# Vision tower on eight cores: the last 64 outputs of the dense down projection as pairs of column tiles, and the squares behind the third projection

## The chip, the cores and the metric

The kernel is one program that runs on all 8 cores of one Trainium2 chip; each core works on two of sixteen images and no core talks to another. The metric is the device time of the slowest core in microseconds (us), as the median over runs. The profile is one execution of the program, taken on its slowest core.

## What is computed

A tower of blocks on 65 tokens of 192 channels (an 8 by 8 grid of patches and a class token). The change lies in the second block, a T5 style encoder with four layers (`_L0_ffn_ref` of the reference, cut here):

```python
for i in range(L):                                   # L = 4
    nx = t5_layer_norm(h, ln1[i])                    # w * x * rsqrt(mean(x*x) + eps)
    q, k, v = nx @ attn_q[i], nx @ attn_k[i], nx @ attn_v[i]     # 192 -> 768, 12 heads of 64
    attn = softmax(q k^T + bias)
    h = h + (attn v) @ attn_o[i]                     # 768 -> 192
    nx = t5_layer_norm(h, ln2[i])
    y = relu(nx @ ffn_wi[i]) @ ffn_wo[i]             # 192 -> 768 -> 192
    if i in (1, 3):
        y = y + moe_ffn(nx, ...)                     # 8 experts, the best 2 per token
    h = h + y
```

Layers 0 and 2 are called dense here, layers 1 and 3 MoE layers. Before the four layers stand a patch embedding and an attention block, behind them another attention block and a feed-forward block with routed experts; these are not touched.

## The kernel before

All data are float32 and lie transposed: channels on partitions, the T = 130 tokens of a core's two images along the free axis. The 192 channels are held as chunk 0 (channels 0 to 127) and chunk 1 (the last 64 channels, stored twice, on partitions 0 to 63 and 64 to 127). So `uT` (the residual stream), `ug` (the stream times the gain of the next norm) and `sq` (the squares of `uT`) all have the shape 128 x 2 x 130.

The kernel is written out by hand, engine by engine; each engine runs its list in order, and counting semaphores hold them together. `wait(engine, count, step, n)` waits for the n-th signal of a step. No scheduler moves anything. TensorE writes to eight PSUM banks, `bank[:, b, :]`.

In the program a product of one weight tile with 130 columns is one call of `mm` (L1231). In the profile it is two MATMUL and two LDWEIGHTS instructions, so "x24" is 12 products.

A dense layer ends with the down projection, 768 to 192. `whole(2, wf, x, ...)` makes chunk 0 from 6 products with 128x128 weights, in bank 2. `whole(3, wc, x, ...)` makes chunk 1 in bank 3, again from 6 products with 128x128 weights: `wc` is a load of its own that holds the last 64 columns of the weights twice side by side, so both halves of the partitions get the result at once. A MoE layer makes chunk 1 another way: `chunk1` (L1246 and on) uses 128x64 weights and writes the even terms to partitions 0 to 63 and the odd terms to 64 to 127. VectorE then copies the bank to `half_y` (`copy_halves`), and one product with the constant `halves` adds the two halves and gives the sum to all 128 partitions (`add_halves`).

VectorE adds the result to the stream in `residual(layer, 1, c, src)`, once for each chunk: in a dense layer it first multiplies by `rstd` (`y_scaled`), then makes `ug` (signal `n_ug`) and adds to `uT` (signal `n_u`); for chunk 0 `ug` comes first. ScalarE squares `uT` into `sq` (signal `n_sq`), TensorE sums the squares over the channels (`squares`, 2 products, signal `n_ms`), ScalarE makes `rstd` with Ln and Exp (signal `n_rs`), and `rows_to_columns` turns it (2 products).

The head of the next layer on TensorE is 12 products of the q and k projections on chunk 0 (`project0`, 3 at a time, banks 0, 1, 2, 3) and 12 on chunk 1 with 64-row weights that run in pairs (`project1_both`). Bank 2 and bank 3 still hold the down projection until VectorE has read them, which is why the third and the fourth `project0` wait.

Weights come from HBM into a ring of 20 slots. SyncE issues the loads in the order of `LOADS`; the load for a slot waits for the last use of what lies in it (`last_use`).

Of the kernel before, what the change touches and what calls it, by code (L numbers as in the profile page):

```python
# [26 lines left out]
T = IMAGES * N  # L27
# [7 lines left out]
F, FC = 768, 6  # L35
FH = FC // 2
HB = HEADS // 2
LAYERS, E = 4, 8
EPS5, EPS6 = 1e-5, 1e-6
MOE_LAYERS = (1, 3)  # L40
# [33 lines left out]
for _l in range(LAYERS):  # L74
    LOADS += [f"{_m}{_l}" for _m in ("q", "k", "v")] + ["a_o"] * (_l == 0) + [f"{_m}{_l}" for _m in ("o", "oc", "wi", "wf")]
    if _l in MOE_LAYERS:
        for _g in range(E // 2 + 1):
            LOADS += [f"w1_{_l}_{_e}" for _e in range(2 * _g, min(2 * _g + 2, E))]
            LOADS += [f"w2_{_l}_{_e}" for _e in range(2 * _g - 2, 2 * _g) if _e >= 0]
    else:  # L80
        LOADS += [f"wc{_l}"]
# [9 lines left out]
HALVED = {name: k for k, name in enumerate([*(f"f{_l}" for _l in MOE_LAYERS), "r"])}  # L91
# [49 lines left out]
def vit_tower(nc, a, out):  # L141
    ctx = ExitStack()
    with ctx:
# [236 lines left out]
        def last_use(k):  # L380
# [13 lines left out]
            if name[:2] == "wc":  # L394
                return y_1.sem, y_1.at(OUTS[f"f{name[-1]}"], 1)
            if name[:2] == "wf":
                layer = int(name[2])
                if layer in MOE_LAYERS:
                    return f_dn.sem, f_dn.at(MOE_LAYERS.index(layer), 1)
                return y_0.sem, y_0.at(OUTS[f"f{layer}"], 1)  # L400
# [39 lines left out]
        def _(sp):  # L440
# [14 lines left out]
            def sources(name, slot):  # L455

                whose = name.replace("oc", "o").replace("wc", "wf")
# [36 lines left out]
                if name[0] != "o" and name not in [f"w{x}{l}" for x in "fc" for l in range(LAYERS) if l not in MOE_LAYERS]:  # L494
                    return [(slot[:, 0:n], w[:, 0:n])]
# [377 lines left out]
        def _(dve):  # L873
# [98 lines left out]
            def residual(layer, which, c, src):  # L972
# [8 lines left out]
                def add():  # L981
                    dve.tensor_tensor(uT[:, c, :], uT[:, c, :], src, ALU.add).then_inc(n_u.sem, 1)  # L982
# [10 lines left out]
                if not c:  # L993
                    add()
# [34 lines left out]
            for layer in range(LAYERS):  # L1029
# [76 lines left out]
                for c in range(2) if layer < LAYERS - 1 else (1, 0):  # L1106
                    if moe and layer < LAYERS - 1 and c:
                        copy_halves(f"f{layer}", 2)
                    wait(dve, (y_0, y_1)[c], OUTS[f"f{layer}"], 1)
                    residual(layer, 1, c, bank[:, 2 + c, 0:T])  # L1110
                    if layer == LAYERS - 1:

                        wait(dve, n_u, layer, 4 - c)
                        dve.tensor_scalar(y_scaled[:, c, :], uT[:, c, :], vecs("ln_f", c), None, ALU.mult).then_inc(f_z, 1)
# [114 lines left out]
        def _(pe):  # L1229
# [241 lines left out]
            for layer in range(LAYERS):  # L1471
# [5 lines left out]
                if layer and layer - 1 == MOE_LAYERS[0]:  # L1477
                    add_halves(f"f{layer - 1}", 2)
                project0(wk, ug, 1, 0)
                squares(layer, 0)  # L1480
                if layer:

                    wait(pe, n_u, layer - 1, 4)
                project0(wq, ug, 2, 1)
                wait(pe, n_ug, layer, 2)
                project0(wk, ug, 3, 1)
                rows_to_columns(layer)
                project1_both(wk, ug, 1, k_full, 2)
# [66 lines left out]
                if layer not in MOE_LAYERS:  # L1555
                    wf, wc, x = loaded(pe, f"wf{layer}"), loaded(pe, f"wc{layer}"), hid[:, 0]
                    wait(pe, f_ev0, layer, 1)
                    whole(2, wf, x, 0, FH)
                    wait(pe, f_ev1, layer, 1)
                    whole(2, wf, x, FH, FH).then_inc(y_0.sem, 1)  # L1560
                    whole(3, wc, x, 0, FC).then_inc(y_1.sem, 1)
                    continue
# [410 lines left out]
```

## Time and profile before

| | us |
|---|---|
| median of 3 runs | 266.94 |
| lowest of them | 266.62 |
| the profiled execution, its time | 268.35 |
| its span, from the first to the last instruction on the slowest core (core 0) | 266.6 |
| spans of the eight cores | 262.5 to 266.6 |
| TensorE busy, of the span | 253.1 |
| VectorE / ScalarE / GpSimd busy | 105.4 / 100.3 / 54.2 |

The profiled execution's own time is 1.75 us over its span and 1.41 us over the median of the runs. In this trace layer 0 of the encoder lies at 32.8 to 58.9 us, layer 1 at 58.9 to 123.7, layer 2 at 123.7 to 150.4 and layer 3 at 150.4 to 215.3. PE stands for TensorE, PEld for its weight loads, DVE for VectorE, ACT for ScalarE, POOL for GpSimd, SP for SyncE; "issue" is time in which an engine waited for nothing that the profile shows.

### The profile page before, as it was taken

What the parts mean: (1) busy time and instruction counts of PE and PEld (TensorE: products, weight loads), DVE (VectorE), ACT (ScalarE), POOL (GpSimd) and SP (SyncE); (2) the same over time, 40 slices, a digit from 0 to 9 for tenths busy, and PEclk for the clock granted to TensorE, in tenths of its full rate; (3) what the DMA queues carried; (4) which work ended last, traced back from release to release, by engine and by line L of the source; (5) the groups of instructions that cost most, each with busy time, mean ns of one, the idle gap of its engine ahead of it and who ended that gap; (6) DMA issues with size and microseconds to landing.
All of it is one profiled execution on the core that took longest, in us unless ns stands there. A gap on an engine that the chain in (4) does not pass through costs nothing.

```text
span 266.6 us, 7519 instructions; the slowest of 8 cores (262.5 to 266.6 us)
## 1 busy us (share of the span) xinstructions
PE 253.1 (95%) x2826; PEld 215.3 (81%) x2826; DVE 105.4 (40%) x273; ACT 100.3 (38%) x256; POOL 54.2 (20%) x76
## 2 busy tenths in 40 slices
PE   7898999999889999999999999999999999999984
PEld 7787985887478889998668966989999986668974
DVE  2335237533634240222463356351222157672351
ACT  2235035523452450140273327332223145673350
POOL 7100215011401060331131113003332530001100
PEclk9999799999999999999999999999999999999999
DMA  6985999999998189889541963333490000000000
GB/s 139 266 252 93 218 217 248 253 328 307 328 352 239 62 215 282 224 244 281 211 144 55 320 216 128 79 103 88 90 309 0 2 0 1 4 2 2 2 0 16
DMA packets 29586, 42.14 MB, mean 158 GB/s; under 512 B 13840, under 2 KB 21648, under 8 KB 29552
## 3 DMA queue, kind: packets, MB, share of 16 engines
q1 hardware_dynamic: 29408, 41.47, 53.5%
q8 instruction: 23, 0.38, 0.6%
q10 hardware_dynamic: 144, 0.20, 0.2%
q14 instruction: 11, 0.09, 0.1%
HBM read 41.56 MB, written 0.10 MB: 156 GB/s over the span
## 4 chain that ended last, share of the span: by engine, by line
PE 87%; issue 4%; DMA 3%; ACT 3%; DVE 2%; SPq 0%; POOL 0%; DVEq 0%; ACTq 0%; POOLq 0%
PE bank L1231 82%; PE bank L1443 3%; DMA ring<-in_weights 3%; PE bank L1723 2%; ACT big L866 1%; ACT big L716 0%; ACT big L830 0%; DVE xc L1126 0%; DVE xn L921 0%; ACT kz L703 0%; ACT rstd L645 0%; DVE mx L1153 0%; ACT rstd L647 0%; DVE hT L1225 0%; PE bank L1630 0%
## 5 line engine op out<-in xcount | busy, mean ns | idle before, releaser
L1231 PE MATMUL bank<-big,ring 128*128 128x130 f32 (+1 forms) x644 | 66.9, 281 | 1.6 <-issue 0.8
L1231 PEld LDWEIGHTS bank<-big,ring 128*128 128x128 f32 (+1 forms) x644 | 60.7, 171 | 6.2 <-issue 4.2
L1231 PE MATMUL bank<-xn,ring 128*128 128x130 f32 (+1 forms) x384 | 36.3, 280 | 0.8 <-DVE xn L921 0.8
L1231 PEld LDWEIGHTS bank<-xn,ring 128*128 128x128 f32 (+1 forms) x384 | 33.7, 189 | 2.7 <-issue 1.2
L607 POOL TENSOR_TENSOR big<-big 128x390 f32<-128x390 f32 x16 | 18.1, 1151 | 59.9 <-ACT big L804 30.0
L1231 PE MATMUL bank<-ug,ring 128*128 128x130 f32 (+1 forms) x288 | 29.1, 281 | 0.2 <-DVE ug L933 0.2
L1103 DVE TENSOR_TENSOR big<-big 128x390 f32<-128x390 f32 x16 | 11.7, 731 | 42.0 <-ACT big L804 33.7
L1231 PEld LDWEIGHTS bank<-ug,ring 128*128 128x128 f32 (+1 forms) x288 | 25.9, 189 | 1.9 <-issue 1.2
L804 ACT ACTIVATE big<-bank 128x390 f32<-128x390 f32 x32 | 13.5, 500 | 34.0 <-PE bank L1231 34.0
L1231 PE MATMUL bank<-ring,ug 128*65 128x384 f32 (+1 forms) x64 | 20.3, 501 | 1.2 <-issue 1.2
L588 POOL TENSOR_TENSOR big<-big,mx 65x390 f32<-65x390 f32 x16 | 13.3, 834 | 28.5 <-DVE mx L1006 28.5
L1231 PE MATMUL bank<-mean_of 128*128 128x128 f32 x98 | 15.9, 319 | 2.3 <-DVE mean_half L883 1.6
L569 POOL TENSOR_SCALAR ug_next<-uT,vec 128x130 f32<-128x130 f32 x14 | 8.4, 615 | 47.3 <-DVE ug L992 42.0
L1231 PEld LDWEIGHTS bank<-mean_of 128*128 128x128 f32 x98 | 14.6, 230 | 2.5 <-issue 2.4
L727 ACT ACTIVATE sq<-uT 128x130 f32<-128x130 f32 x16 | 5.0, 312 | 30.3 <-DVE uT L982 29.9
L1231 PE MATMUL bank<-big,v 128*64 128x65 f32 (+2 forms) x384 | 15.9, 221 | 0.0
L1231 PEld LDWEIGHTS bank<-big,v 128*64 128x64 f32 (+2 forms) x384 | 14.2, 123 | 1.3
L743 ACT ACTIVATE big<-big 65x390 f32<-65x390 f32 x16 | 8.4, 528 | 16.2 <-POOL big L588 16.2
L1044 DVE COPY big<-bank 65x390 f32<-65x390 f32 x16 | 8.9, 558 | 9.7 <-PE bank L1443 9.7
L1231 PEld LDWEIGHTS bank<-kz,qT 64*65 64x65 f32 x192 | 6.8, 134 | 7.2 <-issue 7.2
L1231 PE MATMUL bank<-xc,ring 128*128 128x130 f32 (+2 forms) x112 | 11.3, 282 | 0.5 <-DVE xc L1126 0.3
L1231 PE MATMUL bank<-big,ones 128*64 128x195 f32 (+3 forms) x104 | 10.9, 320 | 0.4
(198 smaller groups left out, 320.8 us busy)
## 6 DMA issues: line engine op xcount, KB each, us to landing
ring<-in_weights SPq DMA_DIRECT2D x50, 576.0 KB, 7.3
ring<-in_weights SPq DMA_DIRECT2D x19, 384.0 KB, 5.5
ring<-in_weights SPq DMA_DIRECT2D x2, 288.0 KB, 7.2
ring<-in_weights SPq DMA_DIRECT2D x4, 128.0 KB, 4.0
ring<-in_weights SPq DMA_DIRECT2D x1, 480.0 KB, 6.8
ring<-in_weights SPq DMA_DIRECT2D x10, 48.0 KB, 4.0
ring<-in_weights SPq DMA_DIRECT2D x7, 64.0 KB, 3.7
ring<-in_weights SPq DMA_DIRECT2D x1, 292.0 KB, 2.8
```

What stands on the lines that cost most here:

```text
L569: pool.tensor_scalar(ug_next[:, c, :], uT[:, c, :], vecs(gain, 2 * layer + c), None, ALU.mult).then_inc(n_next.sem, 1)
L588: return pool.tensor_tensor(p, p, x[:, i, h * HB:(h + 1) * HB].unsqueeze(2).broadcast_to([N, HB, N]), op)
L607: pool.tensor_tensor(x, x, over(cwb[:, e, :], FH), ALU.mult).then_inc(e_mulp.sem, 1)
L727: act.activation(sq[:, c, :], uT[:, c, :], ACT.Square).then_inc(n_sq.sem, 1)
L743: act.activation(P[:, h, i, :], P[:, h, i, :], ACT.Exp).then_inc(p_exp.sem, 1)
L804: act.activation(hid[:, slot(e), s * FH:(s + 1) * FH, :], chunks(bank[:, (0, 4)[e % 2] + s], FH), ACT.Gelu).then_inc(e_act.sem, 1)
L866: act.activation(r2[:, p, 0:n, :], chunks(bank[:, p], n), ACT.Relu).then_inc(r_rel, 1)
L1044: dve.tensor_copy(PT[0:N, h, i, :], bank[0:N, u, 0:HB * N]).then_inc(pt_ev.sem, 1)
L1103: dve.tensor_tensor(x, x, over(cwb[:, e, :], FH), ALU.mult).then_inc(e_muld.sem, 1)
L1231: return pe.matmul(dst, lhs, rhs, start=start, stop=stop)
L1443: last = pe.transpose(bank[0:N, u, k * N:(k + 1) * N], P[:, h, i, k * N:(k + 1) * N], ident[0:N, 0:N])
L1723: last = pe.transpose(bank[0:SCH, transposed_bank(u), k:k + N], bP[:, i, s + x, t * SCH:(t + 1) * SCH], ident[0:N, 0:N])
```

## The change

In the dense layers chunk 1 of the down projection is now made with `chunk1`, from the same load of weights as chunk 0, and added up with `add_halves`, as in the MoE layers. The `wc` load goes away, and the `wf` load of a dense layer becomes the whole matrix, 576 KB in one run of 4608 bytes for each partition, where there were two loads of 384 KB, cut to runs of 512 and 256 bytes. In all layers but the last, `copy_halves` now stands inside `residual` for chunk 0, behind `ug` and ahead of the addition to `uT`; `add_halves` stands behind the first `project0` of the next layer; the third `project0` waits for the third `n_u` in place of the fourth and stands ahead of `squares`; and `rows_to_columns` stands between the two `project1_both`.

```diff
     else:
-        LOADS += [f"wc{_l}"]
...
-HALVED = {name: k for k, name in enumerate([*(f"f{_l}" for _l in MOE_LAYERS), "r"])}
+HALVED = {name: k for k, name in enumerate([*(f"f{_l}" for _l in range(LAYERS)), "r"])}
...
-                return y_0.sem, y_0.at(OUTS[f"f{layer}"], 1)
+                return y_half.sem, y_half.at(HALVED[f"f{layer}"], 1)
...
-                if name[0] != "o" and name not in [f"w{x}{l}" for x in "fc" for l in range(LAYERS) if l not in MOE_LAYERS]:
+                if name[0] != "o":
                     return [(slot[:, 0:n], w[:, 0:n])]
...
                 if not c:
+                    if between:
+                        between()
                     add()
...
-                    if moe and layer < LAYERS - 1 and c:
-                        copy_halves(f"f{layer}", 2)
                     wait(dve, (y_0, y_1)[c], OUTS[f"f{layer}"], 1)
-                    residual(layer, 1, c, bank[:, 2 + c, 0:T])
+                    residual(layer, 1, c, bank[:, 2 + c, 0:T], (lambda: copy_halves(f"f{layer}", 2)) if layer < LAYERS - 1 else None)
...
                 project0(wq, ug, 0, 0)
-                if layer and layer - 1 == MOE_LAYERS[0]:
+                if layer:
                     add_halves(f"f{layer - 1}", 2)
                 project0(wk, ug, 1, 0)
+                if layer:
+                    wait(pe, n_u, layer - 1, 3)
+                project0(wq, ug, 2, 1)
                 squares(layer, 0)
-                if layer:
-                    wait(pe, n_u, layer - 1, 4)
-                project0(wq, ug, 2, 1)
                 wait(pe, n_ug, layer, 2)
                 project0(wk, ug, 3, 1)
+                project1_both(wk, ug, 1, k_full, 2)
                 rows_to_columns(layer)
-                project1_both(wk, ug, 1, k_full, 2)
                 project1_both(wq, ug, 0, q_full, 2)
...
-                    wf, wc, x = loaded(pe, f"wf{layer}"), loaded(pe, f"wc{layer}"), hid[:, 0]
+                    terms = blocks(loaded(pe, f"wf{layer}"), hid[:, 0], FC)
                     wait(pe, f_ev0, layer, 1)
-                    whole(2, wf, x, 0, FH)
+                    chunk0(2, terms[:FH], stop=False)
                     wait(pe, f_ev1, layer, 1)
-                    whole(2, wf, x, FH, FH).then_inc(y_0.sem, 1)
-                    whole(3, wc, x, 0, FC).then_inc(y_1.sem, 1)
+                    chunk0(2, terms[FH:], start=False).then_inc(y_0.sem, 1)
+                    chunk1(2, terms).then_inc(y_half.sem, 1)
```

In the rows of the program's order that follow, `bank` is PSUM, `big` holds the hidden activations, `ring` the weights, `cst` the constant `halves` (or, beside `rstd`, the identity). TensorE, from the down projection of dense layer 0 to the head of layer 1, before:

```order
L1231 MATMUL bank<-big,ring 128x130 x8
L1231 MATMUL bank<-ug,ring 128x130 [waits s_w12,n_ug,s_w13]
L1231 MATMUL bank<-ug,ring 128x130 x5
L1231 MATMUL bank<-sq,mean_of 128x130 [waits n_sq]
L1231 MATMUL bank<-sq,mean_half 128x130
L1231 MATMUL bank<-ug,ring 128x130 [waits n_u]
L1231 MATMUL bank<-ug,ring 128x130 x2
L1231 MATMUL bank<-ug,ring 128x130 [waits n_ug]
L1231 MATMUL bank<-ug,ring 128x130 x2
L1231 MATMUL bank<-cst,rstd 65x1 [waits n_rs]
L1231 MATMUL bank<-cst,rstd 65x1
L1231 MATMUL bank<-ug,ring 128x130 x12
```

The same stretch of TensorE now:

```order
L1227 MATMUL bank<-big,ring 64x130 x6
L1227 MATMUL bank<-ug,ring 128x130 [waits s_w11,n_ug,s_w12]
L1227 MATMUL bank<-ug,ring 128x130 x2
L1227 MATMUL bank<-half_y,cst 128x130 [waits y_copy]
L1227 MATMUL bank<-ug,ring 128x130 x3
L1227 MATMUL bank<-ug,ring 128x130 [waits n_u]
L1227 MATMUL bank<-ug,ring 128x130 x2
L1227 MATMUL bank<-sq,mean_of 128x130 [waits n_sq]
L1227 MATMUL bank<-sq,mean_half 128x130
L1227 MATMUL bank<-ug,ring 128x130 [waits n_ug]
L1227 MATMUL bank<-ug,ring 128x130 x8
L1227 MATMUL bank<-cst,rstd 65x1 [waits n_rs]
```

Six full products at the end of the down projection became six half-width ones, one product with `halves` came in, 9 of the 12 `project0` products now stand ahead of the wait for the squares where 6 stood, and the turning of `rstd` moved behind the k half of `project1_both` (which is in the x8). At the head of layers 2 and 3 the rows are the same.

VectorE, the residual addition at the end of dense layer 0, before:

```order
L978 TENSOR_TENSOR y_scaled<-bank,rstd 128x130 [waits y_0,n_rs]
L992 SCALAR_TENSOR_TENSOR ug<-y_scaled,vec,ug_next 128x130 [waits v_step,n_next]
L982 TENSOR_TENSOR uT<-uT,y_scaled 128x130
L978 TENSOR_TENSOR y_scaled<-bank,rstd 128x130 [waits y_1,n_rs]
L982 TENSOR_TENSOR uT<-uT,y_scaled 128x130 [waits v_step,n_next]
```

and now:

```order
L974 TENSOR_TENSOR y_scaled<-bank,rstd 128x130 [waits y_0,n_rs]
L988 SCALAR_TENSOR_TENSOR ug<-y_scaled,vec,ug_next 128x130 [waits v_step,n_next]
L936 COPY half_y<-bank 128x130 [waits y_half]
L978 TENSOR_TENSOR uT<-uT,y_scaled 128x130
L974 TENSOR_TENSOR y_scaled<-bank,rstd 128x130 [waits y_1,n_rs]
```

The copy of the halves stands between the two uses of chunk 0, and `y_1`, for which chunk 1 waits, is now signalled by the product with `halves` in the next layer's head.

## Rows read from the trace of the kernel before

**Rows 1.** The page: busy time of the engines, and the chain that ended last.

```profile
PE 253.1 (95%) x2826; PEld 215.3 (81%) x2826; DVE 105.4 (40%) x273; ACT 100.3 (38%) x256; POOL 54.2 (20%) x76
PE 87%; issue 4%; DMA 3%; ACT 3%; DVE 2%; SPq 0%; POOL 0%; DVEq 0%; ACTq 0%; POOLq 0%
```

**Rows 2.** Timeline, layer 2's down projection to layer 3's head: start, length, engine, operation.

```profile
147.56 2.92 PE L1231 MATMUL bank<-big,ring 128*128 128x130 f32 x24
149.31 0.29 DVE L978 TENSOR_TENSOR y_scaled<-bank,rstd 128x130 f32<-128x130 f32 x1 [1.78 <-PE bank L1231]
149.78 0.35 DVE L992 SCALAR_TENSOR_TENSOR ug<-y_scaled,vec,ug_next 128x130 f32<-128x130 f32 x1 [0.17 <-DVE y_scaled L978]
150.38 1.58 PE L1231 MATMUL bank<-ug,ring 128*128 128x130 f32 x12
150.65 0.29 DVE L978 TENSOR_TENSOR y_scaled<-bank,rstd 128x130 f32<-128x130 f32 x1 [0.32 <-PE bank L1231]
151.96 0.46 PE L1231 MATMUL bank<-sq,mean_of 128*128 128x130 f32 x2
152.49 1.50 PE L1231 MATMUL bank<-ug,ring 128*128 128x130 f32 x12
153.21 0.31 ACT L647 ACTIVATE rstd<-rstd 128x130 f32<-128x130 f32 x1
153.83 0.34 PE L1231 MATMUL bank<-cst,rstd 128*65 128x1 f32 x4
154.10 1.61 PE L1231 MATMUL bank<-ug,ring 64*128 64x130 f32 x24
155.64 0.86 PE L1231 MATMUL bank<-ring,ug 128*65 128x384 f32 x2
```

**Rows 3.** Timeline, end of MoE layer 1 and head of layer 2.

```profile
123.69 0.94 PE L1231 MATMUL bank<-ug,ring 128*128 128x130 f32 x6
123.87 0.29 DVE L940 COPY half_y<-bank 128x130 f32<-128x130 f32 x1 [0.87 <-PE bank L1231]
124.46 0.39 PE L1231 MATMUL bank<-half_y,cst 128*128 128x130 f32 x2
124.68 0.83 PE L1231 MATMUL bank<-ug,ring 128*128 128x130 f32 x6
125.02 0.29 DVE L982 TENSOR_TENSOR uT<-uT,bank 128x130 f32<-128x130 f32 x1 [0.86 <-PE bank L1231]
125.86 0.46 PE L1231 MATMUL bank<-sq,mean_of 128*128 128x130 f32 x2 [0.35 <-ACT sq L727]
```

**Rows 4.** Timeline of PE in layer 1: a pair of experts down (half width first), the next up.

```profile
97.99 4.43 PE L1231 MATMUL bank<-big,ring 128*64 128x130 f32 x48
102.26 4.38 PE L1231 MATMUL bank<-xn,ring 128*128 128x130 f32 x48
```

**Rows 5.** Timeline, layer 2's attention output: VectorE makes ug, PE starts on it.

```profile
143.88 0.35 DVE L992 SCALAR_TENSOR_TENSOR ug<-bank,vec,ug_next 128x130 f32<-128x130 f32 x1 [1.23 <-PE bank L1231]
144.38 2.45 PE L1231 MATMUL bank<-ug,ring 128*128 128x130 f32 x24
```

**Rows 6.** The critical chain of core 0 in order of time: start, us, what.

```profile
56.07 11.16 PE bank L1231 x120
67.23 1.18 issue
...
78.06 0.80 issue
```

**Rows 7.** The same chain on core 5.

```profile
74.94 1.36 issue
```

**Rows 8.** The page: transfers of instructions, by queue (packets, MB, share of 16 engines).

```profile
q8 instruction: 23, 0.38, 0.6%
```

**Rows 9.** Two stretches: PE, PEld, DVE, ACT, POOL busy; clock, DMA share, GB/s.

```profile
30.00:45.00 15.00, 14.79 (x156) 10.88 (x155) 7.60 (x17) 5.33 (x14) 5.11 (x6) 1.00 0.96 243
65.00:80.00 15.00, 12.92 (x167) 9.11 (x167) 7.93 (x16) 6.88 (x17) 3.33 (x4) 1.00 0.98 337
```

More of the change, by code:

```diff
@@ L79 @@
             LOADS += [f"w2_{_l}_{_e}" for _e in range(2 * _g - 2, 2 * _g) if _e >= 0]
-    else:
-        LOADS += [f"wc{_l}"]
 LOADS += ["b_sc", "b_k", "b_q", "b_o", "shared"] + [f"pair{_p}" for _p in range(E // 2)]
@@ L393, in last_use @@
                 return y.sem, y.at(OUTS["o" + name[-1]], 1)
-            if name[:2] == "wc":
-                return y_1.sem, y_1.at(OUTS[f"f{name[-1]}"], 1)
             if name[:2] == "wf":
@@ L455, in sources @@
             def sources(name, slot):
-                whose = name.replace("oc", "o").replace("wc", "wf")
+                whose = name.replace("oc", "o")
                 w, n = a["weights"][ENTRY[whose]], ENTRIES[ENTRY[whose]][1]
@@ L969, in _, with residual @@
             ln_block(1)
-            def residual(layer, which, c, src):
+            def residual(layer, which, c, src, between=None):
                 n = 2 * which + c + 1
```

## The prediction, made before the changed kernel ran

> **What bounds the kernel now.** I read the page first, the chain of work that ended last second, and then the timeline around the four places where one layer passes to the next. The page shows TensorE busy 253.1 of 266.6 us and the chain lying 87% on it; VectorE and ScalarE are at 40% and 38% [rows 1]. So what counts is TensorE's list: each product that goes or comes, and each place where it stands still. The average hides one thing. Between two layers there is a short loop TensorE, VectorE, ScalarE, TensorE, and what the change is worth is decided by that loop and not by the count of products.
>
> **Unit prices.** Six full products (x12) go from 152.49 to 153.83 [rows 2]: 1.34/6 = 0.223 us for each. Twelve 64-row products that run in pairs go from 154.10 to 155.64: 0.128 each; the two short products ahead of them take 0.27. After an idle moment the first products are slower: three products and the idle start take 123.69 to 124.46, 0.77 for 0.67 [rows 3], so 0.10 for a restart; twelve took 2.82 from 147.56 to 150.38 for 2.68, so 0.14 there. The half-width products with 64 columns, which the change puts in, already run in the MoE layers: 12 of them and 12 full ones take 97.99 to 102.26, 4.27 us [rows 4]; less 12 x 0.223 = 2.68, that is 1.59/12 = 0.13 each. Between VectorE's start on `ug` and TensorE's start on it lie 0.50 us (143.88 to 144.38) [rows 5].
>
> The Trainium skill, TensorEngine Tiling (Array Packing), Theoretical Speedup and Key Properties, gives up to 2x for 64 columns and a drain at a switch of tiling mode. By its 2x a half-width product would be an estimated 0.11 us and six of them 0.67; the trace has 0.13 with the switches in it, and the trace's number is used below.
>
> **Dense layer to next layer (layers 0 to 1 and 2 to 3).** I time it from the start of the down projection, S = 147.56 [rows 2].
> Before: the 12 products end at S+2.82 and the next layer starts at once (150.38). `ug` of chunk 0 was ready in time: VectorE started on it at S+2.22, and S+2.22+0.50 = S+2.72 is ahead of S+2.82. The squares start at S+4.40 (151.96), the projections of the head end at S+8.08 (155.64).
> After:
> - Chunk 0 is unchanged, 0.14+6x0.223 = 1.48; six half-width products add 6x0.13 = 0.79; TensorE is free at S+2.27, 0.55 earlier.
> - But `ug` still comes at S+2.72. TensorE waits 0.45 us. Of the 0.55 saved only 0.10 is left, and the restart takes it back.
> - First projection: 0.77, to S+3.49. VectorE's copy of the halves takes 0.29 [rows 3]; it stands behind `ug` and would start some 0.3 after it, so it is done near S+2.8 and `add_halves` does not wait for it.
> - `add_halves` starts at S+3.49, takes 0.22. In layer 1 VectorE reads its result 0.56 after its start (124.46 to 125.02) [rows 3], here at S+4.05. Before, VectorE read chunk 1 at S+3.09 (150.65). This is the wait that the change adds: chunk 1 is 0.96 later, since its last product stands behind `ug` and a projection.
> - From that read to the start of the squares it was 151.96-150.65 = 1.31, so the squares can start at S+5.36, 0.96 later than before. TensorE meanwhile has six products, from S+3.71 to S+5.05, and idles 0.31. Without the third `project0` moved up it would idle 0.98; that move hides two thirds.
> - Squares with restart 0.53 (151.96 to 152.49), three products 0.67, six paired ones 0.77: S+7.33. `rstd` is ready 153.52-151.96 = 1.56 after the squares start, at S+6.92, so its turning does not wait. Turning 0.27, six paired products 0.77: S+8.37.
> So S+8.37 against S+8.08: **+0.29 us** for each of the two, +0.58. The bound below: if VectorE's results never bound, -0.55+0.22 = -0.33 each. The bound above: 0.98-0.31 = 0.67 more for each if the third projection got stuck too.
> Behind the head nothing gets worse: the scores wait for k and q, which end the same list; k is now evicted earlier.
>
> **MoE layer 1 to layer 2.** `add_halves` was here already. TensorE runs out at 124.68+0.67 = 125.35 and waits for the squares until 125.86 [rows 3]: 0.51, plus the restart of 0.10. After, the third `project0` (0.67) fills that time, and its wait for the third `n_u` is met: VectorE adds chunk 0 right behind its copy at 123.87, near 124.2 to 124.5. Squares start at 126.02. Twelve full products, two of the squares and the pairs are the same work, so the head ends **0.61 us earlier**. What would take the cover away is a copy that comes late; it waits for the half-width products that end just before 123.69.
>
> **Head of layer 0.** The squares' input is there from the start, so the order changes nothing but the time of `rstd`: it comes three products (0.67) later, and its use is now six paired products (0.77) later. Zero.
>
> **Sum on TensorE:** +0.58-0.61 = -0.03 us. The profiled execution would go from 268.35 to 268.3.
>
> **Loads.** TensorE waits for no weights in these layers, so two loads fewer are worth nothing as such. But the transfers matter in another way. On core 0 TensorE stands for 1.18 us at 67.23 and 0.80 at 78.06 with nothing to wait for [rows 6], on core 5 for 1.36 at 74.94 [rows 7]; the chain of core 1 has no such piece. Those of core 0 lie where the DMA engines are 0.98 busy [rows 9]. From 56.07 to 67.23 lie 120 matmuls [rows 6], with as many weight loads and some waits some 256 instructions, and the instruction queue brought 0.38 MB in 23 packets, 16.5 KB each [rows 8]. So I take these gaps for instruction blocks that come late behind the weights. In bytes the change takes 2 x 384 - 576 = 192 KB off each dense layer. At the 243 GB/s of the stretch with cut-up loads and the 337 GB/s of the one with whole loads [rows 9], 2 x 0.393 MB take 3.2 us and 0.59 MB take 1.75: the early queue ends up to 1.5 us sooner. Against it, every later load is issued one slot sooner, 576 KB more in the queue. The stalls of core 0, 1.98 in this execution, can go or grow. Their share in an ordinary run is less, as the median lies 1.41 under the profiled time: about 0.6. I take 0.2 us off for them.
>
> The Trainium skill, Runtime: NRT & Kernel Launch, Instruction fetch mechanics, says that engines refill in blocks of 16 KiB, 256 instructions, and that the cost is mostly hidden. The size agrees with rows 6 and 8. The "mostly hidden" does not hold on cores 0 and 5 here; by it the loads would be worth 0 and the sum would stay at 266.9.
>
> **The number.** 266.94-0.03-0.2 = **266.7 us**, chance 0.56.
>
> **Rivals.**
> - *The VectorE loop does not bind* (0.13). If `ug` reaches TensorE sooner than 0.50, all of 2 x (-0.33) and -0.61 stays: -1.27, 265.7. For it speaks that the margin before was only 0.10; against it that the wait of 0.45 comes from three starts in rows 2 and one in rows 5.
> - *Instruction blocks come later* (0.15). The loads are one slot ahead, so a block can queue behind 576 KB more, and the few added instructions move each block border. One more stall of core 5's size on the slowest core gives 266.9+1.36 = 268.3, **slower** than before. It decides when the queue is still full at the border, from about 50 to 80 us.
> - *The early stalls go* (0.10): -0.6 more, 266.1.
> - *The column pairs do not run together* (0.03). A half-width product then costs 0.223 and the step ends at S+2.82: the 0.45 us of waiting takes up nearly all of it, +0.1 each, 267.1. So even then the time would hardly tell it; the timeline would.
> - Something that none of these has (0.03).
>
> **Range and chances.** About 2% (5.3 us) is what a measurement of this kernel can tell from no change, and no case above comes near it: four stalls of 1.36 would be needed. The range takes in the first two rivals and a little for the size of the stalls: 265.3 to 268.2. Faster by over 2%: 0.02, within 2%: 0.95, slower: 0.03.
>
> **What would show each step.** In the changed kernel's timeline: six half-width products of 0.13 behind the first six in layers 0 and 2; TensorE idle some 0.45 us ahead of the first projection of layers 1 and 3, and 0.3 ahead of their squares; no idle time ahead of layer 2's squares, and its head 0.6 shorter; the heads of layers 1 and 3, from the start of the down projection, 8.4 us. It would be wrong if the pieces called issue between 55 and 80 us grew or went on the slowest core, or if layer 2's copy of the halves held up the third projection.

## The result, and the profile after

| us | before | after |
|---|---|---|
| median of the runs side by side (17 of each) | 266.72 | 267.65 |
| the profiled execution, its time | 268.35 | 267.41 |
| span of the slowest core, and of all cores | 266.6 (262.5 to 266.6) | 265.9 (265.0 to 265.9) |
| median over the runs of the middle core's span (of the eight spans of a run, their median) | 263.6 | 265.35 |

The ratio after to before is 1.0037, 95% interval 1.0021 to 1.0052: the change makes the kernel 0.9 us **slower**. The median of before holds two runs near 300 us in a slower state of the chip; the ratio leaves them out. The middle core's 263.6 for before is that of its runs beside the experiments, 263.5 to 263.65. The prediction was 266.7, slightly faster; the time lies in its range (265.3 to 268.2), but it moved the other way.

The two profiled executions say the opposite, 268.35 and 267.41. The third row of the table says why: in before the cores differ by 4.1 us, and in the profiled run core 0 happened to have two stalls, places where TensorE stands with nothing to wait for [rows 6]; in after they differ by 0.9 us, and all of them are late. So something was added that every core pays, and something that single cores paid went away.

The page of after, busy times, chain and packets, to be held against [rows 1]:

```profile
PE 253.5 (95%) x2830; PEld 214.3 (81%) x2830; DVE 105.6 (40%) x275; ACT 100.4 (38%) x256; POOL 54.2 (20%) x76
PE 88%; issue 4%; DVE 3%; ACT 3%; DVEq 0%; POOL 0%; ACTq 0%; POOLq 0%
DMA packets 25202, 41.74 MB, mean 157 GB/s; under 512 B 10736, under 2 KB 17008, under 8 KB 25168
```

The engines do the same work as before to 0.4 us, and there are 4384 packets fewer than the 29586 of before. So the loss lies in the order of the work and its waits. Timeline of after on core 7, layer 2's down projection to layer 3's head (start, length, engine, operation, idle time before it), against [rows 2]:

```profile
145.31 2.40 PE L1227 MATMUL bank<-big,ring 128*128 128x130 f32 x24
147.54 0.35 DVE L988 SCALAR_TENSOR_TENSOR ug<-y_scaled,vec,ug_next 128x130 f32<-128x130 f32 x1 [0.17 <-DVE y_scaled L974]
148.14 0.91 PE L1227 MATMUL bank<-ug,ring 128*128 128x130 f32 x6 [0.43 <-DVE ug L988]
148.89 0.39 PE L1227 MATMUL bank<-half_y,cst 128*128 128x130 f32 x2
149.45 0.29 DVE L974 TENSOR_TENSOR y_scaled<-bank,rstd 128x130 f32<-128x130 f32 x1 [1.13 <-PE bank L1227]
150.27 0.29 DVE L978 TENSOR_TENSOR uT<-uT,y_scaled 128x130 f32<-128x130 f32 x1 [0.52 <-DVE y_scaled L974]
151.11 0.46 PE L1227 MATMUL bank<-sq,mean_of 128*128 128x130 f32 x2 [0.50 <-ACT sq L723]
151.63 1.70 PE L1227 MATMUL bank<-ug,ring 128*128 128x130 f32 x18
153.27 0.40 PE L1227 MATMUL bank<-cst,rstd 128*65 128x1 f32 x4
153.59 0.94 PE L1227 MATMUL bank<-ug,ring 64*128 64x130 f32 x12
154.46 0.86 PE L1227 MATMUL bank<-ring,ug 128*65 128x384 f32 x2
```

Counted from S = 145.31 the head ends at S+9.15; it was S+8.08 before and S+8.37 was predicted. Two things stand out. First, VectorE idles 0.52 between `y_scaled` and the addition to `uT`, although both are its own; in the same place of layer 0 it idles 0.17. The head of layer 1 behind it, on the same core:

```profile
55.15 2.40 PE L1227 MATMUL bank<-big,ring 128*128 128x130 f32 x24
59.75 0.29 DVE L978 TENSOR_TENSOR uT<-uT,y_scaled 128x130 f32<-128x130 f32 x1 [0.17 <-DVE y_scaled L974]
60.59 0.46 PE L1227 MATMUL bank<-sq,mean_of 128*128 128x130 f32 x2
61.12 1.70 PE L1227 MATMUL bank<-ug,ring 128*128 128x130 f32 x18
62.75 0.40 PE L1227 MATMUL bank<-cst,rstd 128*65 128x1 f32 x4
63.08 0.94 PE L1227 MATMUL bank<-ug,ring 64*128 64x130 f32 x12
63.95 0.86 PE L1227 MATMUL bank<-ring,ug 128*65 128x384 f32 x2
```

Second, the list is slow around the turning of `rstd`: three full and six paired products, which were priced 0.67+0.77 = 1.44, take 61.12 to 62.75, 1.63; the turning takes 0.33 for 0.27, the last six 0.87 (to 63.95) for 0.77. Layer 1's head (S = 55.15) ends at S+8.80 on this core and on core 3, at S+8.71 or S+8.72 on the six others; before it was S+8.09 to S+8.12. Layer 3's was the same on all eight cores, to 0.01, before and after.

End of MoE layer 1 and head of layer 2 in after, against [rows 3]:

```profile
121.68 0.94 PE L1227 MATMUL bank<-ug,ring 128*128 128x130 f32 x6
122.45 0.39 PE L1227 MATMUL bank<-half_y,cst 128*128 128x130 f32 x2
122.68 1.50 PE L1227 MATMUL bank<-ug,ring 128*128 128x130 f32 x12
124.02 0.39 PE L1227 MATMUL bank<-sq,mean_of 128*128 128x130 f32 x2
126.10 0.40 PE L1227 MATMUL bank<-cst,rstd 128*65 128x1 f32 x4
127.30 0.86 PE L1227 MATMUL bank<-ring,ug 128*65 128x384 f32 x2
```

The idle time ahead of the squares is gone, as predicted, but the head takes 5.62 (121.68 to 127.30), for 5.85 before and 5.24 predicted. Layer 0's head went from 5.02 to 5.36. The chain of core 7, its pieces called issue of 0.3 us and more between 50 and 170 us:

```profile
81.48 0.40 issue
...
149.87 0.40 issue
```

On the other cores too these two stand, at 80.7 to 81.5 and 149.1 to 149.9; in before no core has either. The longer pieces between 55 and 80 us are gone: after has none over 0.37 on any core. The second is VectorE's pause shown above. The first is VectorE ahead of `xn` in MoE layer 1; before (core 1) and after (core 7):

```profile
79.93 0.50 DVE L921 TENSOR_TENSOR xn<-ug,rstd 128x130 f32<-128x130 f32 x2 [2.02 <-ACT rstd L647]
```

```profile
81.89 0.50 DVE L917 TENSOR_TENSOR xn<-ug,rstd 128x130 f32<-128x130 f32 x2 [2.37 <-ACT rstd L643]
```

The idle time reads 2.01 or 2.02 on all eight cores of before and 2.37 on all eight of after.

The heads of the four layers, after less before, are +0.35, +0.61, -0.23 and +1.06 us (medians of the eight cores), +1.8 together, with 0.36 more ahead of `xn`. The middle core is 1.75 later.

### The profile page after: what moved, and what is told of

Its sections match the earlier page's. It is cut to its first block, busy times and chain, and to the rows that moved or that the text cites. A ratio compares the mean times of both kernels' runs of the same rounds, so it can differ in the third digit from the quotient of the medians.

```text
span 265.9 us, 7527 instructions; the slowest of 8 cores (265.0 to 265.9 us)
## 1 busy us (share of the span) xinstructions
PE 253.5 (95%) x2830; PEld 214.3 (81%) x2830; DVE 105.6 (40%) x275; ACT 100.4 (38%) x256; POOL 54.2 (20%) x76
## 2 busy tenths in 40 slices
DMA packets 25202, 41.74 MB, mean 157 GB/s; under 512 B 10736, under 2 KB 17008, under 8 KB 25168
## 4 chain that ended last, share of the span: by engine, by line
PE 88%; issue 4%; DVE 3%; ACT 3%; DVEq 0%; POOL 0%; ACTq 0%; POOLq 0%
PE bank L1227 83%; PE bank L1439 3%; PE bank L1719 2%; ACT big L862 1%; DVE y_scaled L974 0%; ACT big L712 0%; ACT big L826 0%; DVE xc L1122 0%; ACT big L661 0%; ACT kz L699 0%; DVE xn L917 0%; ACT rstd L641 0%; DVE ug L988 0%; DVE mx L1149 0%; ACT rstd L643 0%
## 5 line engine op out<-in xcount | busy, mean ns | idle before, releaser
L1227 PE MATMUL bank<-big,ring 128*128 128x130 f32 (+1 forms) x644 | 65.8, 282 | 0.5 <-DVE big L1217 0.4
L1227 PEld LDWEIGHTS bank<-big,ring 128*128 128x128 f32 (+1 forms) x644 | 59.4, 170 | 5.3 <-issue 2.9
L1227 PE MATMUL bank<-ug,ring 128*128 128x130 f32 (+1 forms) x288 | 30.2, 284 | 1.1 <-DVE ug L988 0.9
L997 DVE SCALAR_TENSOR_TENSOR big<-bank,rcol,bias 65x390 f32<-65x390 f32 x16 | 9.8, 613 | 5.6 <-PE bank L1227 5.6
```

The lines of the kernel that those rows point to most:

```text
L997: dve.scalar_tensor_tensor(P[:, h, i, :].rearrange("p (k x) -> p k x", k=2), bank[0:N, 2 * (u % 2):2 * (u % 2) + 2, 0:FH * N], rcol[:, i:i ...
L1227: return pe.matmul(dst, lhs, rhs, start=start, stop=stop)
```

## The experiments

All times below are medians and all ratios are against the kernel before, run beside them. "Middle core" is the median of the eight spans, and of that the median over the runs; it is steadier than the slowest core's and 263.5 to 263.65 for before. The runs were made in several rounds, not all on one chip, so two experiments of different rounds are compared by their ratios to before.

**The turning of `rstd` put back behind both pairs, from after.**

```diff
                 project1_both(wk, ug, 1, k_full, 2)
-                rows_to_columns(layer)
                 project1_both(wq, ug, 0, q_full, 2)
+                rows_to_columns(layer)
```

ScalarE's copy of the turned columns moves behind its evictions of q as well.

> The changed kernel, with the turning of rstd (rows_to_columns, full height) moved from between the two project1_both (64-row weights, in pairs) to behind both, and ScalarE's copy of its result behind its evictions of q. What the switch theory expects: TensorE pays for going from full height to half height and back, three switches where one was; in the trace after, the six k products, the turning and the six q products take some 2.16 us where they took 1.81 before, in all four layers. Behind both they should take 1.81 again, 0.35 less in each head, 1.4 less in all on every core. What the loop theory expects (the loss is in the wait for ug, for the added halves and for the squares alone): those 2.16 stay or go over into a wait for the scores, and the time stays within 0.2 of the changed kernel.

Measured: 266.24, ratio 0.9985 (0.9965 to 1.0006); middle core 263.95, so 1.4 us under after by both. Layer 2's head on core 3:

```profile
120.43 0.94 PE L1224 MATMUL bank<-ug,ring 128*128 128x130 f32 x6
...
123.22 2.37 PE L1224 MATMUL bank<-ug,ring 128*128 128x130 f32 x30
125.78 0.84 PE L1224 MATMUL bank<-ring,ug 128*65 128x384 f32 x2
```

Three full and twelve paired products and the turning now take 2.56 (123.22 to 125.78), and the head 5.35 for 5.62 in after. That is 0.27 less, and it is 0.26 to 0.28 less in each of the four heads, 1.1 us in all, where 0.35 and 1.4 were expected: behind both pairs the turning costs 0.08 more than ahead of both (layer 0's head 5.10 for before's 5.01). The median fell by the 1.4 all the same. The 0.3 us between is not seen in the heads and lies within the intervals.

**That move alone, made in the kernel before.**

```diff
-                rows_to_columns(layer)
                 project1_both(wk, ug, 1, k_full, 2)
+                rows_to_columns(layer)
                 project1_both(wq, ug, 0, q_full, 2)
```

> The kernel before with one edit: the turning of rstd between the two project1_both and not ahead of them, as in the changed kernel. Nothing waits for it here. Switch theory: 0.35 us more in each of the four heads, 1.4 us more on every core. Loop theory: no change beyond 0.1 us in each head, since the products are the same and no wait is near.

Measured: 267.55, ratio 1.0047 (1.0031 to 1.0064); middle core 264.73, +1.1. Layer 3's head, core 5, against the last rows of [rows 2]:

```profile
150.44 2.37 PE L1231 MATMUL bank<-ug,ring 128*128 128x130 f32 x24
152.75 0.40 PE L1231 MATMUL bank<-cst,rstd 128*65 128x1 f32 x4
153.07 0.94 PE L1231 MATMUL bank<-ug,ring 64*128 64x130 f32 x12
153.94 0.86 PE L1231 MATMUL bank<-ring,ug 128*65 128x384 f32 x2
```

From the first of them to the last it is 3.50; before, 152.49 to 155.64, 3.15. All four heads are 0.35 longer on all eight cores, 1.4 together, without anything else of the change; the time and the middle core show 1.1 of it. In the old order TensorE changes its tile height once after the squares (128 rows down to 64), with the turning still ahead of it; in this order three times (down, up for the turning, down again).

The Trainium skill, TensorEngine Tiling (Array Packing), Key Properties, says that changing the tiling mode drains the array. The trace agrees with a cost at each change: two more changes cost 0.35 us, 0.17 each if both cost the same.

**VectorE's list moved by four waits, in after.** Four waits on a semaphore that has long been reached stand at the end of VectorE's first attention block, ahead of the four layers.

```diff
             dve.wait_ge(t_bev, 2)
+            for _ in range(4):
+                dve.wait_ge(t_bev, 2)
```

> The changed kernel with four more waits on VectorE, ahead of the first encoder layer, on a semaphore that has long been reached. In the trace after, VectorE stands 0.40 us for nothing on every core ahead of xn in layer 1 and between y_scaled and the addition to uT at the end of layer 2; from the list of its instructions, these places are about 125 instructions apart (188 and 313), as are two more at 60 and 437. Block theory: the pause belongs to a border between blocks of instructions, so four more instructions move the code by four against the border, both pauses leave the two critical places and fall into waits, and every core is 0.8 us shorter. Rival: the pauses belong to these instructions and what they wait for; then the four waits change nothing, or cost their own 0.1 to 0.2 us.

Measured: 267.43, ratio 1.0037 (1.0021 to 1.0053), no gain where 0.8 us was expected. But both pauses moved. VectorE at its second addition to `uT` in layer 1, and at the end of layer 2:

```profile
78.91 0.29 DVE L978 TENSOR_TENSOR uT<-uT,bank 128x130 f32<-128x130 f32 x1 [0.48 <-PE bank L1229]
...
149.39 0.29 DVE L974 TENSOR_TENSOR y_scaled<-bank,rstd 128x130 f32<-128x130 f32 x1 [1.48 <-PE bank L1229]
149.85 0.29 DVE L978 TENSOR_TENSOR uT<-uT,y_scaled 128x130 f32<-128x130 f32 x1 [0.17 <-DVE y_scaled L974]
```

The two additions of layer 1 that ran as one piece (0.69 for two in before) now have 0.48 between them, and `xn` has its 2.01 back; at the end of layer 2 the idle time is 1.48 ahead of `y_scaled`, where it was 1.13, and 0.17 behind it, where it was 0.52. The pause hangs on the place in the list and not on the instruction. In after's list of VectorE, waits counted, `xn` of layer 1 is entry 188 and the wait ahead of the late addition is entry 313; four entries earlier is where the pauses went, still inside the loop that TensorE waits for.

**Three such waits in the kernel before, with no other change.**

```diff
             dve.wait_ge(t_bev, 2)
+            for _ in range(3):
+                dve.wait_ge(t_bev, 2)
```

> The kernel before with three waits more on VectorE ahead of the encoder layers, on a semaphore that has long been reached; nothing else. Block theory: the borders of VectorE's list lie at places 188 and 312 to 313; three more instructions bring the waits ahead of xn in layer 1 and the addition to uT at the end of layer 2 onto them, as in the changed kernel, so pauses of 0.40 us appear there and every core is 0.4 to 0.8 us longer, though the work is the same. Rival (the pause belongs to the copy of the halves or to the pairs): no pause, no change.

Measured: 266.86, ratio 1.0028 (1.0011 to 1.0045); middle core 264.27, +0.7. Core 1, VectorE and two pieces of the chain:

```profile
80.34 0.50 DVE L921 TENSOR_TENSOR xn<-ug,rstd 128x130 f32<-128x130 f32 x2 [2.37 <-ACT rstd L647]
```

```profile
79.87 0.41 issue
...
258.49 0.41 issue
```

Three waits that are met make the middle core 0.7 us slower: the pause ahead of `xn` is after's, to the hundredth, with no copy of halves, and a second one comes onto the path near the end, on all eight cores. Half of the expectation missed: at the end of layer 2 the late addition idles 0.17 on every core, as in before. In after that addition stands four entries later than in before, and three waits bring it only three. So the share of that pause in after's loss is read from its timeline and was not made in another kernel.

**The third projection ahead of the squares behind the MoE layer only**, all else as before, the turning left ahead of both pairs.

> The kernel before with the third q and k projection ahead of the squares only at the head of layer 2, behind the MoE layer 1, with a wait for the third n_u; everything else as before, the turning ahead of both pairs. The forecast priced this step at 0.61 us less. If it was right, the head of layer 2, from its first projection to the values, takes 5.24 us where it took 5.85, minus nothing else; if the turning now waits for rstd, which comes 0.67 later against it, up to 0.5 us of this is given back (squares to rstd 1.56, three projections and the squares only 1.12) and the head takes some 5.7.

Measured: 265.97, ratio 0.9987 (0.9969 to 1.0004); the middle core's 263.55 is before's. Core 2:

```profile
123.89 0.83 PE L1231 MATMUL bank<-ug,ring 128*128 128x130 f32 x6
125.07 0.37 PE L1231 MATMUL bank<-cst,rstd 128*65 128x1 f32 x4 [0.34 <-ACT rstd L647]
```

The head takes 5.80 for 5.85, where 5.24, or some 5.7 with a wait for `rstd`, was expected. The wait for the squares goes and one for `rstd` comes: with three products fewer between squares and turning, TensorE is there before ScalarE. So the third projection up front pays only if the turning moves back too. The next run has both.

**The kernel before with two moves: third projection ahead of the squares in all heads, turning behind both pairs.** The doubled weights stay.

```diff
-                squares(layer, 0)
-                    wait(pe, n_u, layer - 1, 4)
+                    wait(pe, n_u, layer - 1, 3)
                 project0(wq, ug, 2, 1)
+                squares(layer, 0)
...
-                rows_to_columns(layer)
                 project1_both(wk, ug, 1, k_full, 2)
                 project1_both(wq, ug, 0, q_full, 2)
+                rows_to_columns(layer)
```

> The kernel before, its dense down projection with the doubled weights kept, with two things of the changed kernel: the third projection ahead of the squares (behind a wait for the third n_u) in every layer, and the turning of rstd behind both project1_both as in e1, ScalarE's copy of it behind the evictions of q. It adds no instruction to any engine. By the unit prices: heads of layers 1 and 3 lose the 0.24 of waiting for the squares and the restart, 0.32 less each; the head of layer 2 goes from 5.85 to 5.26, 0.59 less; 1.2 us less than before on every core, and some 1.6 less than e1, which makes the pairs of column tiles themselves, in the dense layers, the loss. If the pairs are no loss, it ends level with e1.

Measured: **265.2**, ratio 0.9952 (0.9935 to 0.9968); middle core 262.6, -1.0. Layer 3's head, core 2:

```profile
143.89 2.92 PE L1228 MATMUL bank<-big,ring 128*128 128x130 f32 x24
...
149.26 2.37 PE L1228 MATMUL bank<-ug,ring 128*128 128x130 f32 x30
151.82 0.84 PE L1228 MATMUL bank<-ring,ug 128*65 128x384 f32 x2
```

7.93 from the start of the down projection, against 8.08 before and 9.15 after: 0.15 less than before, where 0.32 was expected; layer 2's head 5.34. It beats both kernels, and it has no column pairs in the dense layers. It lies under the first experiment by 0.9 us by the two ratios and by 1.3 on the middle core, where 1.6 was expected; that experiment also has VectorE's pauses and the loads of after, so this is not the price of the pairs alone.

**The change with the old head** (squares ahead of the third projection, turning ahead of both pairs): the pairs, their addition and the loads are left.

> The changed kernel with the head of every layer in the old order: the squares ahead of the third projection, that one behind the fourth n_u, and the turning of rstd ahead of both project1_both. Only the pairs of column tiles, the added halves behind the first projection, VectorE's copy ahead of uT and the loads are left. The forecast said that without the third projection moved up TensorE idles 0.98 us ahead of the squares: from the start of the down projection the heads of layers 1 and 3 should then end at 9.1 to 9.2 us where before they end at 8.1, 2.1 us in all, and the head of layer 2 is again 5.85. With VectorE's two pauses of 0.40, which this kernel has too, every core should be 2.5 to 2.9 us longer than before. If the wait for the halves is no loss, the heads end at 8.1 plus the 0.22 of the added product.

Measured: 268.33, ratio 1.0074 (1.0051 to 1.0096); middle core 265.88, +2.3. Layer 3's squares on core 5, and layer 1's on core 6:

```profile
151.90 0.46 PE L1227 MATMUL bank<-sq,mean_of 128*128 128x130 f32 x2 [1.17 <-ACT sq L723]
```

```profile
59.75 0.46 PE L1227 MATMUL bank<-sq,mean_of 128*128 128x130 f32 x2 [0.81 <-ACT sq L723]
```

1.17 idle with the pause of 0.40 in it, and 0.81 in layer 1's head, where there is none; the prediction said 0.98. The heads of layers 1 and 3 end at 9.04 and 9.47, 0.9 and 1.4 later than before, with the pause of 0.40 in layer 3's, and layer 2's is before's 5.85. So in the old order the pairs lose 0.9 to 1.0 in each dense head. The whole is 2.3 on the middle core, under the 2.5 to 2.9 expected, which left out what the loads give.

**After with the turning put back and `add_halves` ahead of the first projection of layers 1 and 3.**

```diff
                 project0(wq, ug, 0, 0)
-                if layer:
+                if layer - 1 in MOE_LAYERS:
                     add_halves(f"f{layer - 1}", 2)
```

with `add_halves` of the dense layers one line above it.

> e1 (the changed kernel with the turning behind both pairs), and after a dense layer the product that adds the halves stands ahead of the first projection and no longer behind it. TensorE stands idle there anyhow. By the unit prices the copy is done 0.15 to 0.25 us later than ug, so TensorE starts that much later, but chunk 1 reaches VectorE 0.6 earlier and the 0.2 to 0.3 us of waiting ahead of the squares goes; in layer 3's head VectorE's pause of 0.40 is then covered too. Expected 0.1 us less than e1 at layer 1's head and up to 0.5 less at layer 3's. If the wait for chunk 1 does not bind, the later start alone counts: 0.2 us more for each head.

Measured: 265.92, ratio 0.9986 (0.9967 to 1.0005), level with the first experiment's 0.9985; middle core 263.3, 0.65 under it (0.5 with the 0.15 by which before's differ). On core 3:

```profile
147.43 0.46 PE L1224 MATMUL bank<-half_y,cst 128*128 128x130 f32 x2 [0.56 <-DVE half_y L933]
147.72 2.17 PE L1224 MATMUL bank<-ug,ring 128*128 128x130 f32 x18
...
148.88 0.29 DVE L975 TENSOR_TENSOR uT<-uT,y_scaled 128x130 f32<-128x130 f32 x1 [0.52 <-DVE y_scaled L971]
```

VectorE's pause is still there (0.52), but chunk 1 is early enough for it: the nine products cover it. The heads of layers 1 and 3 end at 8.19 and 8.34, for 8.45 and 8.88 in the first experiment and 8.11 and 8.08 before. It is the best form of the column pairs tried, and it can't be told from before.

**The loads of after in the kernel before.** Chunk 1 is made from the whole matrix, with columns 64 to 191 as weights and not the last 64 twice. So half of its partitions hold the wrong channels, and the output is not the reference's.

> The kernel before with the loads of the changed one: no doubled load for chunk 1, and the whole matrix in one load for each dense layer; chunk 1 is made with the same 6 full products from columns 64 to 191 of each block, so partitions 0 to 63 of it hold the wrong channels and the output is not the reference's. Order and number of products and of VectorE's instructions are those of before. Relief theory: the pieces called issue between 55 and 80 us on single cores shrink, the core that is slowest comes nearer to the others and the time of the slowest falls by 0.2 to 0.6 us while the median core stays. If the loads are worth nothing, the ratio is 1.000 within its interval.

Measured: 265.38, ratio 0.9968 (0.9951 to 0.9986); middle core 263.07, -0.5. The longest piece called issue between 50 and 90 us is 0.78, on core 5, and seven cores have none over 0.37; before had 1.18 and 0.80 [rows 6] and 1.36 [rows 7]. The time fell by more than the 0.2 to 0.6 expected, and the middle core, which was to stay, fell too.

**Long runs without column pairs.** The kernel with the two moves, the best so far, with the doubled weights laid out in memory as they are used, so that each partition reads 3072 bytes in one run: 17298 packets for 29586.

> e5 (full products with doubled weights, third projection ahead of the squares, turning behind both pairs) with the weights of the four attention outputs and of the two dense down projections laid out in HBM as they lie in the ring: chunk 0 and the doubled last 64 columns each as one run of 3072 bytes for each partition, where the loads gather runs of 512 and 256 bytes. Bytes, loads, their order and every engine's instructions are those of e5. If it is the number of small packets that makes the weight queue late and with it the blocks of instructions, this gives at least what e7 gave (0.3%) on top of e5: 264.2 to 264.8. If e7's gain came from its fewer bytes and its one load fewer in the ring for each dense layer, e9 ends level with e5, near 265.2.

Measured: 266.07, ratio 0.9986 (0.9970 to 1.0003). All stalls over 0.37 between 50 and 120 us are gone on all cores, and still it is 0.9 us above the kernel it was made from. Core 1 of that kernel, then of this one (PE, PEld, DVE, ACT, POOL busy; granted clock, DMA share, GB/s):

```profile
60.00:66.00 6.00, 6.00 (x80) 3.83 (x80) 3.29 (x7) 1.50 (x6) 0.84 (x1) 1.00 1.01 323
```

```profile
60.00:66.00 6.00, 6.00 (x72) 3.74 (x70) 3.20 (x6) 1.26 (x5) 0.83 (x1) 0.85 1.01 329
```

The clock granted in this stretch is 0.85 of full speed, between its two levels of 2.4 and 1.2 GHz (as a mix of the two, 1.8 of the 6 us at the lower). Ahead of it, from 40 to 60 us, TensorE had been no busier than in the other kernel: 19.54 of 20 us here, 19.82 there. On cores 0 to 3 it is 0.85 to 0.89, on cores 4 to 7 1.00. Over the 12 runs cores 0 to 3 have a mean clock of 0.988 to 0.991, cores 4 to 7 of 0.998 and more. A core at full clock (0.999 or more) takes 261.9 here, 262.4 in the best kernel so far and 263.4 in before: at full clock the loads are worth 0.5, and the lower clock of one die took it back.

**Half of that each**, to see which load the clock goes with: the attention outputs in long runs, and the dense down projections.

> The best version so far (third projection ahead of the squares, rstd turned behind both pairs, doubled weights) with one half of the runs of 3072 bytes: only the weights of the attention outputs (o, oc of all four layers) lie in long runs, the dense down projections are cut to 512 and 256 bytes as before. No work is left out. With both halves long the stalls of 0.5 to 1.6 us at 74 us were gone on all eight cores, but cores 0 to 3 had a mean granted clock of 0.988 to 0.991 instead of 0.998 to 1.000, with a dip to 0.85 at 60 to 66 us, so the time was 266.07 and not the 264.2 to 264.8 looked for. Theory A, the clock goes with the denser stream of loads at 40 to 60 us, whichever load it is: each half takes away part of the stalls and shows part of the dip, 265.2 to 266.1, clock of cores 0 to 3 near 0.994. Theory B, the clock has nothing to do with the loads (it is this chip's at that hour): clock 0.998 and no stall at 74 us where the o loads are what the queue is full of, 264.6 to 265.1.

> The best version so far with the other half of the runs of 3072 bytes: only the weights of the dense down projections (wf and wc of layers 0 and 2) lie in long runs, the attention outputs are cut as before. No work is left out. Theory A (the clock goes with the denser stream of loads at 40 to 60 us): 265.2 to 266.1 with the clock of cores 0 to 3 near 0.994. Theory B (the clock has nothing to do with the loads): 264.6 to 265.1 at clock 0.998. The down projections of layer 0 are the load that the prediction was about (3.2 us in two cut-up loads against 1.75 in one whole one): if it is they that hold up the instruction blocks, the pieces called issue between 70 and 85 us are at most 0.4 us here and remain in the run with long attention outputs.

Measured: **264.96**, ratio 0.9942 (0.9923 to 0.9962), and **264.85**, ratio 0.9938 (0.9917 to 0.9959), clock 0.998 to 1.000 on every core in both. Theory B's numbers came for both; theory A's for neither. But the long runs ran on another chip than these, so whether the low clock belongs to both halves together or to that chip's die at that hour stays open (before, beside it, had 0.997 to 0.999 on the same chip). The rest of B, no stall at 74 us with the long attention outputs, did not: there five cores have 0.53 to 2.18. The last run's second guess fell too, that with the long down projections they would be at most 0.4. On its core 7:

```profile
75.04 1.35 issue
```

Of these three runs only the one with both halves was free of them. The number of packets alone does not order them: these two kernels have 21394 and 25490, and after and its forms have 25202, with no such stall near 75 us on any core. The two best kernels differ from their base by less than the intervals can tell.

## Why the prediction was wrong

- **Turning of `rstd` between the pairs: the step that failed.** The prediction wrote "Turning 0.27, six paired products 0.77" behind "six paired ones 0.77", and for layer 0 "Zero". It took the price per product from a stretch that runs the pairs in one piece, and moved an instruction into it as if the price stayed. The runs show 2.16 for 1.81: +0.35 in each of four heads, 1.4 us. By the move undone the time fell 1.4, by the move alone it rose 1.1.
- **VectorE's list.** The prediction named the border of an instruction block that moves with added instructions as a rival, with the size of a stall of TensorE. What came was on VectorE, 0.40 twice, on all cores: +0.8. Of the added instructions only the cost in the loop was counted, not what they do to the places of those behind them.
- **Dense layer to next layer, predicted +0.29.** This term held. Layer 3's head grew by 1.07 (8.08 to 9.15); less 0.35 for the turning and 0.40 for the pause that is +0.32. Layer 1's is +0.26 on six cores and +0.34 on two. Step by step in layer 3: the first projection at S+2.83 for 2.72 (`ug` to product is 0.60, not 0.50), halves at S+3.58 for 3.49, squares at S+5.80 for 5.36, of which the pause is 0.35.
- **MoE layer 1 to layer 2, predicted -0.61.** The head went from 5.85 to 5.62; less the turning's 0.35 that is -0.58. With the turning behind both pairs it is 5.34 to 5.35. The mechanism is right; `rstd` would have bound at once (0.34) had the turning stayed ahead of both.
- **Loads, predicted -0.2.** Measured alone -0.5 on the middle core and -1.0 on the time (interval of the ratio -0.5% to -0.1%). Direction right, size too small: stalls of this kind fall on some core in nearly every run, not now and then, since the slowest of eight counts. That they are blocks of instructions coming late is not shown.
- **The rivals.** "The VectorE loop does not bind" fell: TensorE idles 0.43 ahead of the projections. "Column pairs do not run together" fell: six full products and six half-width ones take 2.40 from 145.31, for 2.92 with twelve full ones. "Instruction blocks come later" gave 268.3, near the measured time, but by luck: the stalls of TensorE that it meant went away, and what came was on another engine. Its 268.3 also lies above the range that was said to take it in. "The early stalls go" came true and was hidden by the rest.

On the middle core: +1.4 (turning) +0.8 (VectorE's pauses) +0.6 (dense heads) -0.6 (layer 2's head) -0.5 (loads) = +1.7, against 1.75 measured (263.6 to 265.35). With the 1.1 measured for the turning alone it is 1.4. The turning and the loads were each measured by a run of their own; pauses of the same size were made in the kernel before, one of them at the same place. The other two terms are differences of starts in the timelines.

## What to carry to other kernels

Before an instruction is moved into a run of paired or half-height products, count the changes of tile shape in the new order, and price the stretch by a row that has as many of them. When instructions are added to an engine, also look at what stands behind them in its list at the places where a pause may fall, even on an engine that is 40% busy: here three waits that were already met cost the middle core 0.7 us. On eight cores compare the middle core's span as well as the time: it told a common loss of 1.75 us from a gain that only the slowest core had.

## What the runs showed of the hardware

- A full-height product put between two runs of paired 64-row products: 0.35 us for the two more changes of tile height, beside products of 0.128 to 0.223.
- VectorE pauses 0.40 us at places fixed by its list and not by the instruction, on all cores. In after two of them are on the path, at entries 188 and 313, waits counted, 125 apart; four waits ahead moved both to instructions four entries earlier in the program. A wait that is met counts as an entry. Others can be hidden where VectorE idles anyway; the two that an expectation names at entries 60 and 437 are on no core's chain.
- The Trainium skill, Runtime: NRT & Kernel Launch, Instruction fetch mechanics, calls the crossing of a block of 256 instructions mostly hidden. Here the pauses are 0.40 us where the engine is needed at once. No run shows that they are such crossings, and their distance is 125 entries and not 256.
- Stalls of TensorE of 0.5 to 2.2 us near 75 us stood on some cores in before (29586 packets) and in the kernels with 25490 and 21394; none stood there in after (25202) or in the kernel with 17298. In before's order with after's loads one of 0.53 was left. They grow rarer with fewer small transfers, but the number of packets does not settle it, and what TensorE waits for there is not shown.
- The cores of one die were granted 0.85 to 0.89 of full speed for 6 us in a kernel whose TensorE was no busier than in another that was not slowed. What set it off is open.
